# Token-shift stage: order of group 0's products and group 1's differences, and the queue of the vector loads

## The chip, the core and the metric
The kernel runs on one core of one Trainium2 chip. The metric is the device time of one execution in microseconds (us), from the core's first to its last instruction with what lies around them. Times of single instructions are from one profiled execution. Engines are written as in the rows: PE is TensorE's matmul, PEld its weight load, DVE VectorE, ACT ScalarE, POOL GpSimd, SP the sync engine; a q behind the name (SPq, POOLq) is the engine's instruction queue.

## What is computed
The reference takes x (2 x 1024 x 256) and a condition row and computes, in float32: a mixture of experts with 8 experts, two for each token, plus a shared expert; an RWKV time mix ("attention") on its output; a condition layer; and a second mixture of experts with 16 experts. The change lies at the start of the time mix, with xx the difference to the token before:

```
xx  = xshift - x
xxx = x + xx * time_maa_x
m   = tanh(xxx @ time_maa_w1)            # four low-rank parts of 32 columns
m   = einsum('btfl,flc->fbtc', m, time_maa_w2)
xf  = x + xx * (time_maa_f + m_f)        # for f in w, k, v, r
r, k, v = xr @ W_r, xk @ W_k, xv @ W_v
ww  = time_decay + tanh(xw @ time_decay_w1) @ time_decay_w2
w   = exp(-exp(ww))
```

Its x is (shared + routed) / 3 of the first mixture.

## The kernel before
The kernel is one program in stages: router, shared expert, 39 expert slots of the first mixture (to about 227 us), the stage `mix_and_project` (about 228 to 358 us), the recurrence with the second router (to about 625 us), 47 expert slots of the second mixture, and the combination. `mix_and_project` is a block of its own: all engines start it together, and the instructions of the next part stand behind its end.

The stage treats the 1024 positions of both sequences in NI = 4 groups i of W = 256 positions, 512 columns for both sequences together. For each group:

- GpSimd gathers each token's two expert rows from HBM (`gather(i)`, L904): 4 tiles of 128 tokens, 2 gathers each, into 4 pairs of buffers `gb`. For i > 0 it first waits for the sum that used the buffer in group i - 1.
- VectorE sums the rows with their gates and the shared expert's (`sums(i)`, L930 and L933).
- TensorE turns the sums to columns (job "turn", L819), and ScalarE copies them to `qT` (`token_columns(i)`, L864).
- VectorE makes xx (L938) and xxx (L944) in `differences(i)`. It waits there for both column copies of the group.
- TensorE makes the mixing product (job "mix", L824) and ScalarE its tanh (L875).
- TensorE makes eight shift products (job "shift", L829), in the order of `SHIFT_ORDER`, which is r, k, w, v. For each of the four, VectorE runs a "pass": two shifts out of PSUM (L969) and an addition over both halves (L975), about 2.58 us.
- TensorE multiplies the shifted inputs for r and k (L837), for the decay (job "low", L842) and v (L848), and later the decay's second product (job "dec", L854). ScalarE copies r and k (L883), takes the tanh of the decay (L889) and its exponential (L892). VectorE copies v (L952) and bounds the rates (L958).

What sets the order. TensorE's instructions follow the list `jobs`. Job n writes PSUM bank n modulo 6 (BANKS = 6), and waits until the result of job n - 6 has been taken out. Before, the list begins with turn of group 0 (jobs 0, 1), mix 0 (2), eight shifts of group 0 (3 to 10), turn of group 1 (11, 12), mix 1 (13), r and k of group 0 (14 to 17), eight shifts of group 1 (18 to 25), turn of group 2 (26, 27), low, v and dec of group 0 (28 to 32), mix 2 (33), and so on. ScalarE's order is written out by hand in the same sense. VectorE's order is `sums(0)`, `differences(0)`, and for each group i: `sums(i + 1)`, four passes of group i, `differences(i + 1)`, then v and rates of group i - 1.

Nine vectors of the parameters (mixing weights, decay, norm weights, bonus) are loaded as 18 rows (`vec_rows`, L910) on GpSimd's queue between the gathers of group 0 and those of group 1. TensorE turns them (L808) behind the turn jobs of group 0, and ScalarE copies them to `vec` (L870) behind the column copies of group 0. VectorE waits for `vec` ahead of `differences(0)`. The sync queue loads eight weights (L797 to L800), and TensorE waits for all of them ahead of mix 0.

Of the kernel before, what the change touches and what calls it, by code (L numbers as in the profile page):

```python
# [13 lines left out]
P = 128  # L14
# [3 lines left out]
KC = D // P  # L18
# [687 lines left out]
def mix_and_project(nc, d, t):  # L706


    NI = 4
# [8 lines left out]
    with ExitStack() as ctx:  # L718
# [30 lines left out]
        for i in range(NI + 1):  # L749
            jobs += [("mix", i)] if i < NI else []  # L750
            jobs += [(x, i - 1, c) for x in "rk" for c in range(KC)] if i else []
            jobs += [("shift", i, f, c) for f in SHIFT_ORDER for c in range(KC)] if i < NI else []
            jobs += [("turn", i + 1, b) for b in range(B)] if i + 1 < NI else []
            jobs += [("low", i - 1), ("v", i - 1, 0), ("v", i - 1, 1), ("dec", i - 1, 0), ("dec", i - 1, 1)] if i else []
# [39 lines left out]
        @block.sync  # L794
        def _(sp):
            for name, cols in (("maa_w1", maa1), ("W_r", wr), ("W_k", wk), ("W_v", wv), ("decay_w1", dw1)):
                sp.dma_start(cols[:], d[name].rearrange("(k p) n -> p k n", p=P)).then_inc(ld, 16)  # L797
            sp.dma_start(maa2[:], d["maa_w2"].rearrange("f l c -> (f l) c")).then_inc(ld, 16)
            sp.dma_start(dw2[0:DEC, :], d["decay_w2"]).then_inc(ld, 16)
            sp.dma_start(dw2[DEC:DEC + 1, :], d["decay"].unsqueeze(0)).then_inc(ld, 16)  # L800

        @block.tensor
        def _(pe):
            for n, job in enumerate(jobs):
                kind, i = job[0], job[1]
                if n == B:
                    pe.wait_ge(vec_in, 16 * len(names))
                    nc.tensor.transpose(pv[:, 0:len(names) * KC], vec_rows[:],  # L808
                                        t["ident"][0:len(names) * KC, 0:len(names) * KC]).then_inc(vec_turned, 1)
                    pe.wait_ge(ld, 16 * 8)  # L810
                if n >= BANKS:
# [46 lines left out]
        def _(act):  # L858
# [8 lines left out]

            token_columns(0)
            act.wait_ge(vec_turned, 1)
            nc.scalar.activation(vec[:], pv[:, 0:len(names) * KC], ACT.Copy).then_inc(vec_ready, 1)  # L870
            act.wait_ge(vec_ready, 1)
            for i in range(NI + 1):
                if i < NI:
                    arrived(act, ("mix", i))
                    nc.scalar.activation(mix[i % 2][:], bank(("mix", i))[:], ACT.Tanh).then_inc(mix_ready, 1)  # L875
                if i == 0:
                    token_columns(1)
                    continue
                g = i - 1
                for x, store in (("r", t["r_all"]), ("k", t["k_all"])):  # L880
                    for c in range(KC):
                        arrived(act, (x, g, c))
                        nc.scalar.activation(chunks_of(store, g, c),  # L883
                                             bank((x, g, c))[:].rearrange("p (b j x) -> p b j x", b=B, x=CH),
                                             ACT.Copy).then_inc(rk_ready, 1)
                if i + 1 < NI:
                    token_columns(i + 1)
# [8 lines left out]
        def _(pool):  # L896
# [9 lines left out]

            gather(0)
            for n, name in enumerate(names):
                src = d[name].rearrange("h i -> (h i)") if name == "faaaa" else d[name]
                pool.dma_start(vec_rows[n * KC:(n + 1) * KC, :], src.rearrange("(k p) -> k p", p=P)).then_inc(vec_in, 16)  # L910
            gather(1)
            for i in range(2, NI):
                gather(i)
# [4 lines left out]
        def _(dve):  # L918
# [44 lines left out]
            for i in range(NI):  # L963
                if i + 1 < NI:
                    sums(i + 1)
                for n, f in enumerate(SHIFT_ORDER):
# [8 lines left out]
                    nc.vector.tensor_tensor(s, s, token_cols(i, 0), ALU.add).then_inc(shifted_ready, 1)  # L975
                if i + 1 < NI:
                    differences(i + 1)
# [1027 lines left out]
```

## Time and profile before

| | us |
|---|---|
| median of 3 runs (lowest, highest) | 1001.05 (998.41, 1002.56) |
| the profiled execution | 1004.06 |
| its span, first to last instruction | 1002.4 |
| TensorE matmul busy in the span | 855.2 (85%) |
| VectorE busy | 398.5 (40%) |
| ScalarE busy | 318.1 (32%) |
| GpSimd busy | 256.0 (26%) |
| mean granted TensorE clock | 0.929 of full |

The busy shares are means over stages with different limits. Within 228 to 358 us they say little, as the engines take turns in waiting for each other, so that stretch is read from its timeline and its waits. Timelines give the start of an instruction (or of a merged run of like ones), its duration, the engine, the line of the kernel, output and inputs by name, and in brackets how long the engine had been idle before it and what ended that. `pw` are the six PSUM banks.

### The profile page before, as it was taken

What the parts mean: (1) busy time and instruction counts of PE and PEld (TensorE: products, weight loads), DVE (VectorE), ACT (ScalarE), POOL (GpSimd) and SP (SyncE); (2) the same over time, 40 slices, a digit from 0 to 9 for tenths busy, and PEclk for the clock granted to TensorE, in tenths of its full rate; (3) what the DMA queues carried; (4) which work ended last, traced back from release to release, by engine and by line L of the source; (5) the groups of instructions that cost most, each with busy time, mean ns of one, the idle gap of its engine ahead of it and who ended that gap; (6) DMA issues with size and microseconds to landing.
All of it is one profiled execution on the core that took longest, in us unless ns stands there. A gap on an engine that the chain in (4) does not pass through costs nothing.

```text
span 1002.4 us, 15243 instructions
## 1 busy us (share of the span) xinstructions
PE 855.2 (85%) x4837; PEld 692.4 (69%) x4837; DVE 398.5 (40%) x1174; ACT 318.1 (32%) x847; POOL 256.0 (26%) x487
## 2 busy tenths in 40 slices
PE   6499989982599989899998783699999999999990
PEld 5355569871244455677777663699999999999990
DVE  0523324333776455777777846011111111111115
ACT  2011112210122245566665427132323223232320
POOL 1078102227510020222223220122222232322210
PEclk9999979995788989999999975799999999999995
DMA  7261039984200020000000002899999999999947
GB/s 260 101 243 63 0 93 336 348 293 125 76 26 1 0 65 1 1 6 11 12 11 17 12 9 77 325 354 336 342 350 333 356 332 357 334 348 334 339 167 262
DMA packets 76108, 176.82 MB, mean 176 GB/s; under 512 B 17967, under 2 KB 46978, under 8 KB 64034
## 3 DMA queue, kind: packets, MB, share of 16 engines
q1 hardware_dynamic: 64146, 148.38, 41.4%
q0 software_dynamic: 9744, 25.84, 7.4%
q10 hardware_dynamic: 2176, 2.10, 0.6%
q8 instruction: 19, 0.31, 0.1%
q14 instruction: 23, 0.19, 0.1%
HBM read 151.51 MB, written 24.77 MB: 176 GB/s over the span
## 4 chain that ended last, share of the span: by engine, by line
PE 43%; DVE 6%; ACT 6%; DMA 4%; issue 3%; POOL 1%; SPq 1%; DVEq 0%; POOLq 0%; ACTq 0%
PE b_yp L533 16%; PE b_hp L524 16%; PE wkv_pm L1165 4%; DMA b_xr<-tokens,b_token 2%; DVE wkv_A L1576 2%; PE wkv_pa L1187 2%; ACT wkv_rp L1384 2%; PE b_tp L513 1%; ACT wkv_left L1436 1%; PE wkv_pz L1202 1%; ACT wkv_yn L1422 1%; PE wkv_pf L1224 1%; PE wkv_py L1247 1%; DMA both<-picked 1%; ACT wkv_rfull L1431 1%
## 5 line engine op out<-in xcount | busy, mean ns | idle before, releaser
L563 ACT ACTIVATE b_hT<-b_hp,b_ba 128x128 f32<-128x128 f32 x376 | 102.3, 383 | 244.8 <-PE b_hp L524 244.8
L524 PEld LDWEIGHTS b_hp<-b_xT,b_wa 128*128 128x128 f32 x1504 | 176.5, 193 | 4.1 <-issue 1.8
L524 PE MATMUL b_hp<-b_xT,b_wa 128*128 128x128 f32 x1504 | 177.0, 276 | 1.2 <-DVE b_xT L574 1.2
L533 PE MATMUL b_yp<-b_wb,b_hT 128*128 128x256 f32 x752 | 169.9, 379 | 0.0
L533 PEld LDWEIGHTS b_yp<-b_wb,b_hT 128*128 128x128 f32 x752 | 139.3, 190 | 17.0
L624 POOL DMA_INDIRECT picked<-b_yo,b_dest x47 | 46.7, 994 | 248.9 <-DVE b_token L593 223.4
L574 DVE COPY b_xT<-b_tp 128x256 f32<-128x256 f32 x47 | 20.0, 425 | 160.6 <-PE b_tp L513 160.6
L583 DVE TENSOR_TENSOR b_yo<-b_yp,b_bb 128x256 f32<-128x256 f32 x47 | 20.0, 425 | 146.7 <-PE b_yp L533 146.7
L1165 PE MATMUL wkv_pm<-span,rate 128*128 128x512 f32 x128 | 62.4, 618 | 3.4 <-ACT wkv_right L1366 2.0
L1576 DVE COPY_PREDICATED wkv_A<-pick,wkv_pa 128x256 f32<-128x256 int32 x80 | 44.1, 551 | 41.4 <-PE wkv_pa L1187 39.2
L630 POOL DMA_INDIRECT b_xr<-tokens,b_token x47 | 45.6, 970 | 45.2 <-DVE b_token L593 31.2
L1504 POOL TENSOR_TENSOR wkv_newton<-wkv_seed 128x4 f32<-128x4 f32 x48 | 11.5, 240 | 164.8 <-DVE wkv_seed L1627 162.2
L1187 PEld LDWEIGHTS wkv_pa<-wkv_rp,wkv_kq 128*128 128x128 f32 x384 | 46.4, 192 | 5.7 <-issue 5.7
L524 PEld LDWEIGHTS a_hp<-a_xT,a_wa 128*128 128x128 f32 x312 | 41.4, 199 | 10.4 <-DVE a_xT L574 3.4
L1187 PE MATMUL wkv_pa<-wkv_rp,wkv_kq 128*128 128x128 f32 x384 | 48.1, 275 | 0.0
L524 PE MATMUL a_hp<-a_xT,a_wa 128*128 128x128 f32 x312 | 44.1, 287 | 3.9 <-DMA a_wb<-in_W2e 2.7
L617 POOL DMA_DIRECT2D outs<-a_yo x39 | 21.1, 542 | 99.3 <-DVE a_yo L581 99.3
L201 POOL DMA_INDIRECT rows<-x_tok,a_row x32 | 31.2, 974 | 52.6 <-POOLq L309 43.1
L533 PE MATMUL a_yp<-a_wb,a_hT 128*128 128x256 f32 x156 | 40.9, 386 | 0.0
L1165 PEld LDWEIGHTS wkv_pm<-span,rate 128*128 128x128 f32 x128 | 22.5, 198 | 25.0 <-issue 15.9
L248 PE MATMUL hp<-xT,w 128*128 x64 | 32.0, 624 | 9.0 <-DVEq L273 9.0
L267 ACT ACTIVATE sig<-hp 128x512 f32<-128x512 f32 x16 | 9.6, 597 | 84.8 <-PE gp L248 84.8
(301 smaller groups left out, 1310.7 us busy)
## 6 DMA issues: line engine op xcount, KB each, us to landing
b_wa<-in_W SPq DMA_DIRECT2D x47, 1024.0 KB
b_wb<-in_W SPq DMA_DIRECT2D x47, 1024.0 KB
a_wa<-in_W1e SPq DMA_DIRECT2D x39, 256.0 KB, 3.6
a_wb<-in_W2e SPq DMA_DIRECT2D x39, 256.0 KB, 4.5
b_bb<-in_b SPq DMA_DIRECT2D x47, 128.0 KB
rows<-zero SPq DMA_DIRECT2D x1, 4992.0 KB, 22.0
a_xr<-rows SPq DMA_DIRECT2D x39, 128.0 KB, 4.1
outs<-a_yo POOLq DMA_DIRECT2D x39, 128.0 KB, 4.2
```

Of the source, the lines that this page charges most:

```text
L201: pool.indirect_dma_start(d["rows1"], bass.IndirectOffsetOnAxis(t["a_row"][:, k, tt:tt + 1], 0), t["x_tok"][:, tt, :], None).then_inc(rows ...
L248: last = nc.tensor.matmul(o[:, c % 2, :], w[:, k, c * P:(c + 1) * P], t["xT"][:, k, bass.ds(g * (GT * P), GT * P)], start=(k == 0), stop=( ...
L524: last = nc.tensor.matmul(hp[b % 2][:, c // 4, c % 4, :], wa[b][:, k, c * P:(c + 1) * P], xT[b][:, k, :], start=(k == 0), stop=(k == KC - 1))
L533: last = nc.tensor.matmul(yp[b % 2][:, 0:D], hT[b][:, c, :], wb[b][:, c, :], start=(c == 0), stop=(c == C - 1))
L563: last = nc.scalar.activation(hT[b][:, c, :], hp[b % 2][:, c // 4, c % 4, :], ACT.Relu, bias=ba[b][:, c:c + 1])
L617: pool.dma_start(outs[bass.ds(s, 1), :, :].rearrange("s p c -> (s p) c"), yo[b][:]).then_inc(stored[b], 16)
L624: pool.indirect_dma_start(outs, bass.IndirectOffsetOnAxis(dest[b][:, 0:1], 0), yo[b][:], None).then_inc(stored[b], 16)
L630: pool.indirect_dma_start(xr[b][:], None, d["tokens2"], bass.IndirectOffsetOnAxis(token[b][:, 0:1], 0)).then_inc(rows_in[b], 16)
L1165: nc.tensor.matmul(pm[s % 2][:], rate[:, B * c + b, kk * P:(kk + 1) * P], span[:, side, :], start=True, stop=True).then_inc(masks_done, 1)
L1187: last = nc.tensor.matmul(pa[u % 2][:, place_l, c * CH:(c + 1) * CH], keys, rp[par][:, l, c * B + b].rearrange("p h n -> p (h n)"), start= ...
L1384: last = nc.scalar.activation(rp[par][hs, some, :, h, :], rd[hs, some.start - 1:some.stop - 1].rearrange("p l (q n) -> p l q n", q=Q), ACT ...
L1576: ins = nc.vector.copy_predicated(A[b][:].rearrange("p h (n s m) -> p h n s m", s=2, m=m)[:, :, :, 1, :], pick[:, l, :].bitcast(I32).rearr ...
```

## The change
Four edits, all in `mix_and_project`:

1. In `jobs`, for i = 1 alone, the four products of r and k of group 0 stand ahead of mix 1 instead of behind it: they are jobs 13 to 16 and mix 1 is job 17. ScalarE's order follows: copies of r and k of group 0, then the tanh of mix 1.
2. VectorE makes `differences(1)` behind the second pass of group 0 instead of behind the fourth. `differences(2)` and `differences(3)` stay where they were.
3. The nine vector loads stand at the head of the sync queue, ahead of the weights, instead of on GpSimd's queue, where `gather(1)` now follows `gather(0)` directly.
4. TensorE turns the vectors first of all, and ScalarE copies them ahead of the column copies of group 0.

No arithmetic is added or removed.

```diff
--- before.py
+++ after.py
@@ -747,8 +747,9 @@
 
         jobs = [("turn", 0, b) for b in range(B)]
         for i in range(NI + 1):
-            jobs += [("mix", i)] if i < NI else []
-            jobs += [(x, i - 1, c) for x in "rk" for c in range(KC)] if i else []
+            products = [(x, i - 1, c) for x in "rk" for c in range(KC)] if i else []
+            mixing = [("mix", i)] if i < NI else []
+            jobs += products + mixing if i == 1 else mixing + products
             jobs += [("shift", i, f, c) for f in SHIFT_ORDER for c in range(KC)] if i < NI else []
             jobs += [("turn", i + 1, b) for b in range(B)] if i + 1 < NI else []
             jobs += [("low", i - 1), ("v", i - 1, 0), ("v", i - 1, 1), ("dec", i - 1, 0), ("dec", i - 1, 1)] if i else []
@@ -793,6 +794,9 @@
 
         @block.sync
         def _(sp):
+            for n, name in enumerate(names):
+                src = d[name].rearrange("h i -> (h i)") if name == "faaaa" else d[name]
+                sp.dma_start(vec_rows[n * KC:(n + 1) * KC, :], src.rearrange("(k p) -> k p", p=P)).then_inc(vec_in, 16)
             for name, cols in (("maa_w1", maa1), ("W_r", wr), ("W_k", wk), ("W_v", wv), ("decay_w1", dw1)):
                 sp.dma_start(cols[:], d[name].rearrange("(k p) n -> p k n", p=P)).then_inc(ld, 16)
             sp.dma_start(maa2[:], d["maa_w2"].rearrange("f l c -> (f l) c")).then_inc(ld, 16)
@@ -803,10 +807,11 @@
         def _(pe):
             for n, job in enumerate(jobs):
                 kind, i = job[0], job[1]
-                if n == B:
+                if n == 0:
                     pe.wait_ge(vec_in, 16 * len(names))
                     nc.tensor.transpose(pv[:, 0:len(names) * KC], vec_rows[:],
                                         t["ident"][0:len(names) * KC, 0:len(names) * KC]).then_inc(vec_turned, 1)
+                if n == B:
                     pe.wait_ge(ld, 16 * 8)
                 if n >= BANKS:
                     pe.wait_ge(*taken_by(jobs[n - BANKS]))
@@ -865,24 +870,35 @@
                                          bank(("turn", i, b))[:].rearrange("p (k w) -> p k w", w=W), ACT.Copy,
                                          scale=1.0 / 3.0).then_inc(q_ready, 1)
 
-            token_columns(0)
-            act.wait_ge(vec_turned, 1)
-            nc.scalar.activation(vec[:], pv[:, 0:len(names) * KC], ACT.Copy).then_inc(vec_ready, 1)
-            act.wait_ge(vec_ready, 1)
-            for i in range(NI + 1):
-                if i < NI:
-                    arrived(act, ("mix", i))
-                    nc.scalar.activation(mix[i % 2][:], bank(("mix", i))[:], ACT.Tanh).then_inc(mix_ready, 1)
-                if i == 0:
-                    token_columns(1)
-                    continue
-                g = i - 1
+            def mixed(i):
+                arrived(act, ("mix", i))
+                nc.scalar.activation(mix[i % 2][:], bank(("mix", i))[:], ACT.Tanh).then_inc(mix_ready, 1)
+
+            def receptances_and_keys(g):
                 for x, store in (("r", t["r_all"]), ("k", t["k_all"])):
                     for c in range(KC):
                         arrived(act, (x, g, c))
                         nc.scalar.activation(chunks_of(store, g, c),
                                              bank((x, g, c))[:].rearrange("p (b j x) -> p b j x", b=B, x=CH),
                                              ACT.Copy).then_inc(rk_ready, 1)
+
+            act.wait_ge(vec_turned, 1)
+            nc.scalar.activation(vec[:], pv[:, 0:len(names) * KC], ACT.Copy).then_inc(vec_ready, 1)
+            token_columns(0)
+            act.wait_ge(vec_ready, 1)
+            for i in range(NI + 1):
+                if i == 0:
+                    mixed(0)
+                    token_columns(1)
+                    continue
+                g = i - 1
+                if i == 1:
+                    receptances_and_keys(0)
+                    mixed(1)
+                else:
+                    if i < NI:
+                        mixed(i)
+                    receptances_and_keys(g)
                 if i + 1 < NI:
                     token_columns(i + 1)
                 arrived(act, ("low", g))
@@ -904,12 +920,7 @@
                         pool.indirect_dma_start(gb[q][:, k, :], None, d["outs1"],
                                                 bass.IndirectOffsetOnAxis(t["a_row"][:, k, tile:tile + 1], 0)).then_inc(got[q], 16)
 
-            gather(0)
-            for n, name in enumerate(names):
-                src = d[name].rearrange("h i -> (h i)") if name == "faaaa" else d[name]
-                pool.dma_start(vec_rows[n * KC:(n + 1) * KC, :], src.rearrange("(k p) -> k p", p=P)).then_inc(vec_in, 16)
-            gather(1)
-            for i in range(2, NI):
+            for i in range(NI):
                 gather(i)
             for used in t["used"]:
                 pool.sem_clear(used)
@@ -973,7 +984,9 @@
                     s = shifted[i % 2][f][:].rearrange("p k b w -> p (k b) w")
                     dve.wait_ge(moved, 8 * i + 2 * n + 2)
                     nc.vector.tensor_tensor(s, s, token_cols(i, 0), ALU.add).then_inc(shifted_ready, 1)
-                if i + 1 < NI:
+                    if i == 0 and n == 1:
+                        differences(1)
+                if 0 < i < NI - 1:
                     differences(i + 1)
                 if i:
                     values(i - 1)
```

## Rows read from the trace of the kernel before

**Rows 1.** Chain that ended last: start us, us, what; stage's end
```profile
362.50 5.47 DMA cw_br<-in_br
```

**Rows 2.** Waits of VectorE, 226 to 350: total us, times, longest
```profile
DVE shifted L969 <- PE pw L829: 21.4, 3, 8.6
DVE res L930 <- DMA gb<-outs,a_row: 13.5, 7, 6.3
```

**Rows 3.** Timeline of group 0's start: start us, us, engine, line, operation
```profile
227.94 0.39 SPq L797 DMA_DIRECT2D maa<-in_maa_w  x1
...
231.54 0.48 SPq L800 DMA_DIRECT2D dw<-in_decay  x1
232.57 0.95 POOL L904 DMA_INDIRECT gb<-outs,a_row  x1 [0.30 <-issue]
...
235.97 0.48 DVE L930 SCALAR_TENSOR_TENSOR res<-gb,a_gate,acc 128x256 f32<-128x256 f32 x1
...
238.56 0.58 POOL L910 DMA_DIRECT2D vec_rows<-in_maa_x  x1
...
242.21 0.60 ACT L864 ACTIVATE qT<-pw 128x512 f32<-128x512 f32 x1 [3.86 <-PE pw L819]
...
243.43 1.02 POOL L904 DMA_INDIRECT gb<-outs,a_row  x1 [0.30 <-issue]
...
244.77 1.24 DVE L938 TENSOR_TENSOR xx<-qT 128x1024 f32<-128x1024 f32 x1 [3.34 <-ACT vec L870]
...
247.60 3.75 PE L824 MATMUL pw<-xxx,maa 128*128 128x512 f32 x4 [3.09 <-DVE xxx L944]
```

**Rows 4.** Tile gb, the gathers
```profile
DMA to landing us min/median/max: 2.7/2.8/4.9
```

**Rows 5.** Tile vec_rows, the vectors
```profile
DMA to landing us min/median/max: 1.6/1.6/2.0
```

**Rows 6.** Timeline of group 0's shifts
```profile
251.46 0.60 ACT L875 ACTIVATE mix<-pw 128x512 f32<-128x512 f32 x1 [6.72 <-PE pw L824]
...
255.18 0.48 DVE L930 SCALAR_TENSOR_TENSOR res<-gb,a_gate,acc 128x256 f32<-128x256 f32 x1 [1.54 <-DMA gb<-outs,a_row]
...
256.10 1.41 DVE L969 SCALAR_TENSOR_TENSOR shifted<-pw,vec,xx 128x512 f32<-128x512 f32 x2
...
258.68 1.40 DVE L969 SCALAR_TENSOR_TENSOR shifted<-pw,vec,xx 128x512 f32<-128x512 f32 x2
...
261.49 0.60 ACT L864 ACTIVATE qT<-pw 128x512 f32<-128x512 f32 x1 [0.25 <-PE pw L819]
...
269.23 3.42 PE L824 MATMUL pw<-xxx,maa 128*128 128x512 f32 x4 [7.78 <-DVE xxx L944]
```

**Rows 7.** Timeline, products of group 0 and shifts of group 1
```profile
272.49 3.60 PE L837 MATMUL pw<-shifted,wr 128*128 128x512 f32 x8
...
279.45 3.94 PE L829 MATMUL pw<-mix,maa 32*128 32x512 f32 x16
...
280.61 1.61 DVE L969 SCALAR_TENSOR_TENSOR shifted<-pw,vec,xx 128x512 f32<-128x512 f32 x2 [7.86 <-PE pw L829]
```

**Rows 8.** Windows: stretch, us, busy us (count), PEclk, DMA share, GB/s
```profile
232.00:233.00 1.00, 0.00 (x0) 0.00 (x0) 0.00 (x0) 0.00 (x0) 0.70 (x2) 0.50 1.08 352
...
250.00:252.00 2.00, 1.36 (x2) 0.00 (x0) 0.97 (x2) 0.54 (x1) 1.70 (x2) 0.57 0.43 123
...
272.00:273.00 1.00, 1.00 (x4) 0.52 (x3) 0.72 (x2) 0.31 (x1) 0.69 (x2) 0.91 0.32 102
...
292.00:294.00 2.00, 2.00 (x10) 1.67 (x9) 1.97 (x4) 0.38 (x1) 0.00 (x0) 0.83 0.00 0
```

**Rows 9.** Timeline of group 1, low product and mixing 2
```profile
286.77 3.67 PE L842 MATMUL pw<-shifted,dw 128*64 128x512 f32 x4 [1.26 <-DVE shifted L969]
...
296.78 1.88 PE L824 MATMUL pw<-xxx,maa 128*128 128x512 f32 x4
```

## The prediction

> **What bounds the kernel now.** The page comes first: TensorE is the busiest engine over the whole span, but the change touches only one stage, from about 228 to 358 us, so shares of the whole say little about it. The chain of waits shows what a gain there is worth. At the stage's end the sync engine issues the loads of the next part, and from 362.50 TensorE waits for the last of them [rows 1]. Nothing of the next part starts before the stage ends, and the chain runs on from there to the end of the kernel. So a microsecond saved at the end of this stage is a microsecond of the kernel, and one saved inside it counts only as far as it reaches the end.
>
> Inside the stage I read the waits of VectorE [rows 2]: it stood 21.4 us, in three pieces, waiting for TensorE's shift products, and 13.5 us for the gathered rows. The timeline says how these alternate. In group 0, VectorE is the late one: tanh of the first mixing product starts at 251.46, but VectorE is at the sums of group 1, which stand ahead of the shifts of group 0 and wait for gathers, until 256.10 [rows 6]. Then it runs 4 passes of 2.58 us (256.10 to 258.68 is one) and only then the differences of group 1, so that TensorE starts mixing product 1 at 269.23 after 7.78 us of idleness. From there TensorE is the late one: mixing 1, then r and k of group 0, then shift products of group 1 at 279.45, for which VectorE waits [rows 7]. From group 1 on the order is unchanged by the edit, so the start of VectorE's first shift of group 1, 280.61, is the checkpoint: what it gains, the stage gains, but for the clock.
>
> **Part 1: vectors on the sync queue.** Nine small loads leave GpSimd's queue, where they took 238.56 to 243.43, 4.87 us, ahead of the gathers of group 1 [rows 3]. Those gathers start 4.87 us earlier. Each waits for the sum that frees its buffer; the last sum of group 0 is over before its column copy at 242.21 [rows 3], and its buffer's gathers come up at about 246, so they pass freely. The last sum of group 1, which waited for its gather until 255.18, begins at 250.31, and VectorE is free for the first shift at 251.23 in place of 256.10 [rows 6]. On the sync queue seven issues lie between 227.94 and 231.54 [rows 3], 0.51 each, so nine cost 4.6 us. Two things queue behind them. First, the weights: they are all issued by 236.6, and TensorE wants them for mixing product 0, about 245.6; that cover of 9 us hides them, and past it each microsecond would cost one. Second, the vectors themselves: issued by 232.6, and at most 2.0 to land on GpSimd's queue [rows 5] (the trace has no such load on the sync queue; even 5 us would do), they are there before both first tiles of group 0 are summed. Their transposition and ScalarE's copy, now first, lie beside that wait. Differences 0 therefore wait only for the second column copy, which ends at 242.81, and start at 242.84 instead of 244.77, 1.93 earlier [rows 3].
>
> The price is contention. The weights' burst moves from 228 to 232.5, that is from gathers 1 to 3 onto gathers 4 to 8 of group 0. The burst fills the engines (352 GB/s, share 1.08 [rows 8]), and the slowest gather took 4.9 us against a median of 2.8 [rows 4]. So the last gather of group 0, issued at about 237.6, just ahead of the first vector load, pays between nothing and 2.1 us. It now comes 5.1 us behind the burst's start, much as the fourth did before, issued at 232.57, 4.6 behind 227.94; that one had landed by 235.97, when its sum began without a wait [rows 3], at most 3.4 us after its issue. I take 0.4 us, and keep 0 and 2.1 for the range. A gain (the first gathers land earlier) doesn't count, as the sums end with the last.
>
> The Trainium skill ("Trainium Kernel Development and Optimization", Key Constraints) says that transfers issued from different engines share the same 16 DMA engines, and that spreading them only saves issue time. By it, the 4.87 us are saved as issue time alone and the data still pay on the shared engines, which speaks against this part; the sum by its dearest case would be 1.7 us poorer, as in rival (b).
>
> **Part 2: where group 0's shifts start.** Mixing product 0 starts at 245.64 + 0.4; tanh followed 3.86 after the start (247.60 to 251.46 [rows 3, 6]), so it runs from 249.9 to 250.5, and shift products start 0.05 later. The first shift on VectorE follows TensorE's by 1.16 at the full clock (279.45 to 280.61 [rows 7]), and by an estimate of 2.0 at the half one. That gives 251.7 to 252.6, later than the 251.23 of the sums; I take 252.1. Gain here: 4.0.
>
> **Part 3: differences of group 1 in mid group.** They move from behind pass 4 to behind pass 2, which starts at 254.7. They need ScalarE's second column copy of group 1, whose transposition waits for a bank that pass 2 frees: from pass 2's start (258.68) to the end of that copy (261.49 + 0.60) it took 3.41 us [rows 6], at the half clock; by an estimate 2.7 at the full one. VectorE is done with pass 2 after 2.58, so the new wait stalls it for 0.1 to 0.9 us, and passes 3 and 4 are queued behind it. Differences start at 258.0 and take 2.6 (1.24 + 1.42, slightly overlapped [rows 3]), so pass 3 starts at 260.6. What waits for that: the jobs share six banks in turn. r's first product (job 13) takes the bank of pass 3's first shift (job 7), so it can't start before 261.4 though its data are ready long before; k's first waits likewise for pass 4, about 263.9, which is hidden behind r.
>
> **Part 4: the products ahead of mixing 1.** TensorE runs r and k of group 0 (3.60 from 272.49, and k as long again, 6.86 in all at the full clock [rows 7]) and then mixing 1 (1.88 at the full clock [rows 9]): 8.8 us. It starts after some 3.5 us of idleness, counted from the transpositions of pass 2. Mixing 0 and 1 both met the half level, 1.2 GHz, after their gaps. Slices granted 0.57, 0.91 and 0.83 [rows 8] hold the rises back to full; with 0.5 before and 1.0 after, these lie at 251.7, 272.2 and 292.7. That is 4.1, 2.95 and 5.9 us behind the start of work (247.60, 269.23, 286.77 [rows 3, 6, 9]). A stretch at half speed loses half of itself: 1.5 to 3.0, I take 2.15. Mixing 1 ends at 272.3. In the old order tanh lay behind r and k; now nothing covers it: 0.60 + 0.1, so shift products start at 273.0 and VectorE at 274.1, against 280.61. **Gain: 6.5 us.** The sums of group 2 end by 269.5 and are hidden. The swap by itself (products first) doesn't gain here: the same five jobs run on TensorE either way, and the uncovered tanh costs 0.7. The gain is that of the earlier sums and the earlier differences.
>
> **After that** groups 1 to 3 keep their order and come 6.5 earlier, with the clock as the unknown. Group 1 took 10.0 us from its low product to mixing 2 (286.77 to 296.78 [rows 9]), 5.9 of it at half, so a dip that falls away gives 2.9, and a new one in group 3 takes as much. I take no change.
>
> **Sum.** Profiled span 1002.4 - 6.5 = 995.9, and with the 1.66 around it (1004.06 - 1002.4) 997.6 for a profiled execution. That one lay 3.0 above the median of the three runs, 1001.05; on the median the forecast is 994.5.
>
> **The rivals.**
> (a) The clock helps: it stays full through r, k and mixing 1, which gives 2.15, and pass 2's copy comes 0.7 earlier: 991.7; with group 1's dip gone as well, 988.8. For it: the gap before r is only some 3.5 us. Against: mixing 0 and 1 met the half clock.
> (b) Much is given back: the last gather of group 0 pays 2.1 instead of 0.4, and the clock rises after 5.9: 994.5 + 1.7 + 0.8 = 997.0; with a new dip in group 3, 999.9. For it: the burst does fill the engines. Against: the fourth gather's price.
> (c) Slower: the clock doesn't rise in r, k and mixing 1 of group 0, since bank waits now stand ahead of them. At half these take 17.2 (2 x 6.86 + 3.42 [rows 6]) and not 10.95, 6.2 lost; if group 1 stays at half too, the 4.1 us that it ran at full double, 4.1 more: 994.5 + 10.3 = 1004.8. It turns into a loss where 8.65 us are lost to the clock, that is from 17.3 us at half behind 261.4 beyond what group 1 has now. Against: all three stretches in the rows rose within 5.9.
> (d) The change doesn't do what it says: bank waits hold r, k and mixing 1 so far back that only the 4.0 of part 2 are left: 997.0. For it: job 13 does wait for pass 3. Against: the wait ends at 261.4, 7.8 ahead of 269.23.
>
> **How the numbers follow.** Forecast 0.62, (a) 0.14, (b) 0.12, (d) 0.08, (c) 0.04. The forecast's own spread (clock 1.5 to 3.0, stall 0.1 to 0.9, contention, the spread of runs) is 992 to 997. The range takes in part of (a), (d) and most of (b): 990.5 to 999.0. A measurement of this kernel tells about 0.5%, 5.0 us, from no change, so the bound is 996.0: above it lie (b), (d) and the upper end of the forecast. Faster 0.67, same 0.30, slower 0.03.
>
> **What would show each step.** Gathers of group 1 starting at 238.6 and the last sum of group 1 at 250.3; the copy of the vectors ahead of the first column copy; VectorE's first shift at 252; a short wait before differences 1, near 258; r's first product at 261.4, released by VectorE's pass 3; tanh 1 behind the last k copy near 272; VectorE's first shift of group 1 at 274. Wrong would be: a wait of TensorE for the weights at mixing 0, a last gather of group 0 landing past 242.5, r starting well before 261, or the stage ending outside 349 to 354 with the checkpoint at 274.

## The result and the profile after

| | before | after |
|---|---|---|
| median of 20 runs each, us | 1002.78 | 996.11 |
| ratio, 95% interval | | 0.994 (0.9919 to 0.996) |
| span of the profiled execution | 1002.4 | 994.9 |
| stage, from its first sync instruction to the next part's | 130.07 | 125.89 |
| the same start to the checkpoint (VectorE's first shift of group 1) | 52.67 | 49.13 |

By the ratio the changed kernel is 0.6% faster, 6.0 us, with 4.0 to 8.1 as the interval. The three runs of before that stood ahead of the prediction had 1001.05 as their median; the twenty have 1002.78. Two profiles of the changed kernel show a gain in the stage of 4.2 and 4.3 us (the second is run e8_same below). The profiled spans differ by 7.5 us, but 4.0 of that lie ahead of the stage: it starts at 223.97 instead of 227.94 [rows 3], although nothing was edited there. So from here on times in the stage are offsets from its first sync instruction (for before, subtract 227.94).

The timeline of the changed kernel's group 0, up to the sums of group 1 (columns as in [rows 3]):

```profile
223.97 0.33 SPq L799 DMA_DIRECT2D vec_rows<-in_maa_x  x1
...
226.41 0.26 SPq L799 DMA_DIRECT2D vec_rows<-in_faaaa  x1
226.71 0.40 SPq L801 DMA_DIRECT2D maa<-in_maa_w  x1
...
228.49 0.19 ACT L886 ACTIVATE vec<-pv 128x18 f32<-128x18 f32 x1 [9.14 <-PE pv L812]
...
234.55 0.48 DVE L941 SCALAR_TENSOR_TENSOR res<-gb,a_gate,acc 128x256 f32<-128x256 f32 x1 [4.21 <-DMA gb<-outs,a_row]
234.86 1.00 POOL L920 DMA_INDIRECT gb<-outs,a_row  x1 [0.30 <-issue]
...
237.34 0.48 DVE L941 SCALAR_TENSOR_TENSOR res<-gb,a_gate,acc 128x256 f32<-128x256 f32 x1
237.43 1.22 POOL L920 DMA_INDIRECT gb<-outs,a_row  x1 [0.30 <-DVE res L944]
...
240.21 1.66 POOL L920 DMA_INDIRECT gb<-outs,a_row  x1 [0.30 <-issue]
...
242.64 3.75 PE L829 MATMUL pw<-xxx,maa 128*128 128x512 f32 x4 [3.56 <-DVE xxx L955]
...
246.50 0.60 ACT L875 ACTIVATE mix<-pw 128x512 f32<-128x512 f32 x1 [6.78 <-PE pw L829]
...
247.73 0.48 DVE L941 SCALAR_TENSOR_TENSOR res<-gb,a_gate,acc 128x256 f32<-128x256 f32 x1 [1.59 <-DMA gb<-outs,a_row]
```

The nine vector loads took 0.30 us each on the sync queue (223.97 to 226.41 are eight steps), not 0.51, so the weights' burst began 2.7 behind the stage's start instead of 4.6. The copy of the vectors is done long before the column copies. Both answer to [rows 3]. What went otherwise is the second sum, which starts at 10.6 behind a late gather. It was 8.03 in [rows 3]. The last sum of group 0 starts at 13.37, against 12.48 before. The slowest gather now landed after 5.3 us, against 4.9 in [rows 4]:

```profile
DMA to landing us min/median/max: 2.7/2.8/5.3
```

Mixing 0 started at 18.67 (before 19.66), and the gathers of group 1 started 4.6 us earlier (10.89 against 15.49), but did not keep their pace. Most gather instructions take 0.95 us; of the eight of group 1, four took 1.22, 1.66, 1.14 and 1.01, so that the last one was issued 3.45 us earlier than before and not 4.6. They did not wait for a sum: the idle time ahead of each is the usual 0.30, at 237.43 too, where the row names VectorE's sum; the one that frees that buffer is the second, over at 235.6. Why they took longer is not shown. The last sum starts at 23.76 instead of 27.24, 3.5 earlier.

The timeline from the first shifts on (it answers to [rows 6, 7, 9]):

```profile
249.26 0.75 DVE L980 SCALAR_TENSOR_TENSOR shifted<-pw,vec,xx 128x512 f32<-128x512 f32 x1 [0.52 <-PE pw L834]
...
250.96 0.75 DVE L980 SCALAR_TENSOR_TENSOR shifted<-pw,vec,xx 128x512 f32<-128x512 f32 x1 [0.96 <-PE pw L834]
...
252.89 1.40 DVE L980 SCALAR_TENSOR_TENSOR shifted<-pw,vec,xx 128x512 f32<-128x512 f32 x2
...
256.40 1.22 DVE L949 TENSOR_TENSOR xx<-qT 128x1024 f32<-128x1024 f32 x1 [0.85 <-ACT qT L869]
...
258.99 1.40 DVE L980 SCALAR_TENSOR_TENSOR shifted<-pw,vec,xx 128x512 f32<-128x512 f32 x2
...
259.79 6.25 PE L842 MATMUL pw<-shifted,wr 128*128 128x512 f32 x8 [4.06 <-DVE shifted L980]
...
269.31 1.88 PE L829 MATMUL pw<-xxx,maa 128*128 128x512 f32 x4
...
271.23 0.60 ACT L875 ACTIVATE mix<-pw 128x512 f32<-128x512 f32 x1 [1.12 <-PE pw L829]
...
273.10 1.61 DVE L980 SCALAR_TENSOR_TENSOR shifted<-pw,vec,xx 128x512 f32<-128x512 f32 x2 [5.20 <-PE pw L834]
...
279.26 3.28 PE L847 MATMUL pw<-shifted,dw 128*64 128x512 f32 x4 [1.26 <-DVE shifted L980]
...
287.76 1.88 PE L829 MATMUL pw<-xxx,maa 128*128 128x512 f32 x4
...
349.86 0.89 SPq L1134 DMA_DIRECT2D cw_cond_col<-in_cond  x2
```

In pass 1 the two shifts no longer follow one another: 25.29 and 26.99, each waiting for its product. Pass 2 starts at 28.92, differences 1 at 32.43, pass 3 at 35.02, and r at 35.82, 0.80 behind pass 3's start. Tanh 1 starts at 47.26, and the checkpoint is 49.13. The slices (columns as in [rows 8]) show why pass 1 was slow: the clock stayed at 1.2 GHz until about 41.

```profile
245.97:247.97 2.00, 1.25 (x4) 0.72 (x6) 0.41 (x2) 0.60 (x1) 1.47 (x2) 0.50 0.33 86
249.97:251.97 2.00, 2.00 (x9) 0.70 (x4) 1.01 (x3) 0.00 (x0) 1.70 (x2) 0.50 0.38 104
261.97:263.97 2.00, 2.00 (x3) 0.70 (x3) 1.97 (x3) 0.36 (x1) 0.00 (x0) 0.50 0.00 0
263.97:265.97 2.00, 2.00 (x5) 0.81 (x4) 1.93 (x5) 0.24 (x1) 0.55 (x1) 0.76 0.00 0
```

VectorE's waits (as [rows 2]) are hardly smaller in sum, though the stage is shorter: the wait for shift products has five pieces now instead of three.

```profile
DVE shifted L980 <- PE pw L834: 20.2, 5, 8.6
DVE res L941 <- DMA gb<-outs,a_row: 12.1, 5, 4.6
```

### The profile page after: what moved, and what is told of

Same layout as the page of the kernel before. It is cut to its first block, busy times and chain, and to the rows that moved or that the text cites. A ratio compares the mean times of both kernels' runs of the same rounds, so it can differ in the third digit from the quotient of the medians.

```text
span 994.9 us, 15243 instructions
## 1 busy us (share of the span) xinstructions
PE 856.7 (86%) x4837; PEld 693.7 (70%) x4837; DVE 398.4 (40%) x1174; ACT 317.5 (32%) x847; POOL 252.4 (25%) x478
## 4 chain that ended last, share of the span: by engine, by line
PE 43%; ACT 6%; DVE 6%; DMA 5%; issue 3%; POOL 1%; DVEq 0%; POOLq 0%; ACTq 0%
PE b_yp L533 15%; PE b_hp L524 14%; PE wkv_pm L1178 4%; DMA b_xr<-tokens,b_token 4%; PE wkv_pa L1200 2%; DVE wkv_A L1589 2%; ACT wkv_rp L1397 1%; PE wkv_pz L1215 1%; ACT wkv_left L1449 1%; PE b_tp L513 1%; ACT wkv_yn L1435 1%; PE wkv_pf L1237 1%; PE wkv_py L1260 1%; DVE sum L695 1%; DVE sum L700 1%
## 5 line engine op out<-in xcount | busy, mean ns | idle before, releaser
L920 POOL DMA_INDIRECT gb<-outs,a_row x32 | 32.5, 1015 | 20.9 <-DVE res L944 10.3
```

The costliest lines, as they stand in the source:

```text
L920: pool.indirect_dma_start(gb[q][:, k, :], None, d["outs1"], bass.IndirectOffsetOnAxis(t["a_row"][:, k, tile:tile + 1], 0)).then_inc(got[q] ...
```

## The experiments

All are the changed kernel with parts undone or added. "The swap" is r and k of group 0 ahead of mixing 1, "differences 1" are `differences(1)`, and "the burst" is the weights' loads on the sync queue. A "pass 2" column splits the path to the checkpoint: up to pass 2 the gathers, sums and the clock decide; behind it, the order of jobs and differences. Whole times are ratios to before, run beside it.

| kernel | pass 2 | from there to the checkpoint | checkpoint | stage | ratio, 95% interval |
|---|---|---|---|---|---|
| before | 30.74 | 21.93 | 52.67 | 130.07 | |
| after | 28.92 | 20.21 | 49.13 | 125.89 | 0.994 (0.9919 to 0.996) |
| e8_same, after again | 29.03 | 19.92 | 48.95 | 125.73 | 0.9943 (0.9918 to 0.9967) |
| e1_vectors | 26.96 | 22.75 | 49.71 | 128.32 | 1.0028 (1.0000 to 1.0056) |
| e10_vectors_again | 26.68 | 23.00 | 49.68 | 128.50 | 0.9984 (0.9952 to 1.0017) |
| e5_order_only | 30.73 | 21.66 | 52.39 | 130.87 | 1.0012 (0.9988 to 1.0037) |
| e3_no_swap | 27.00 | 19.08 | 46.08 | 124.87 | 0.9954 (0.9924 to 0.9985) |
| e2_no_mid | 26.51 | 17.14 | 43.65 | 122.18 | 0.9947 (0.9924 to 0.9969) |
| e11_no_mid_again | 29.02 | 16.84 | 45.86 | 122.74 | 0.9933 (0.9906 to 0.996) |
| e4_weights_late | 26.39 | 19.86 | 46.25 | 123.77 | 0.9962 (0.9936 to 0.9988) |
| e6_warm | 27.08 | 17.58 | 44.66 | 119.70 | 0.9888 (0.9853 to 0.9923) |
| e7_no_mid_warm | 26.26 | 16.28 | 42.54 | 115.46 | 0.9889 (0.9854 to 0.9923) |
| e9_all | 26.32 | 16.82 | 43.14 | 118.29 | 0.986 (0.9829 to 0.9891) |
| e12_late_warm | 26.42 | 14.87 | 41.29 | 117.29 | 0.9889 (0.9831 to 0.9948) |

The whole time scatters by more than most of these differences. In the profiles, what comes behind the stage took between 638.0 (e1_vectors) and 649.6 us (e3_no_swap), with no order by the edits (644.4 before, 645.0 after). So the stage is read from the profiles, and the whole only from its interval.

**The vectors alone.** The change without the swap and without the differences in mid group (ScalarE's order follows):

```diff
-            jobs += products + mixing if i == 1 else mixing + products
+            jobs += mixing + products
...
-                    if i == 0 and n == 1:
-                        differences(1)
-                if 0 < i < NI - 1:
+                if i < NI - 1:
```

> The vectors go on the sync queue and are turned first; the order of products and differences is that of before. All offsets are from the stage's first sync instruction to VectorE's first shift of group 1 (52.7 us before, 49.1 after). Theory: in the changed kernel the early sums bring less than the 4.0 us of my step, because TensorE makes group 0's shift products at the half clock and pass 1 of VectorE has to wait for them (3.6 us instead of 2.6). Then the vectors alone leave pass 2 at 28.9, differences 1 end at 39.3, and the checkpoint is 50.7: 2.0 of the 3.5 us. Rival: the early sums bring 4.0 us by themselves and the other edits cost; then 48.7. Total against before: 2 us (theory) or 4 us (rival) faster.

Checkpoint 49.71, and the stage 1.75 us shorter. But the way there wasn't that of the theory: pass 2 came at 26.96, 3.8 ahead of before, as my step had said (26.8 in offsets), and the rest took 22.75. The clock had risen by 22 here, and pass 1 took 2.58:

```profile
250.09 1.40 DVE L976 SCALAR_TENSOR_TENSOR shifted<-pw,vec,xx 128x512 f32<-128x512 f32 x2
...
252.67 1.40 DVE L976 SCALAR_TENSOR_TENSOR shifted<-pw,vec,xx 128x512 f32<-128x512 f32 x2
```

(timeline, and below it the slices of e1_vectors)

```profile
247.71:249.71 2.00, 1.31 (x9) 1.22 (x12) 0.51 (x2) 0.60 (x1) 1.70 (x2) 1.00 0.36 115
...
251.71:253.71 2.00, 1.40 (x5) 0.45 (x5) 2.00 (x3) 0.00 (x0) 1.60 (x2) 1.00 0.49 131
```

So neither description fits in full. The early sums do bring their 4 us where the clock is up, and behind them 0.8 to 1.1 is given back: mixing 1 started at 37.51, and the clock rose 4.6 us behind it, against 2.95 in before. The same kernel again:

> The vectors alone once more, nothing edited: its first profile had a stage 1.75 us shorter than before (checkpoint 49.7 against 52.7), but its whole time was 2.6 us longer in the median. Theory: the stage gains 2 to 3 us and the whole times differ by what the other stages scatter; then the whole lies between 4 us below before and 2 above, and the checkpoint at 49 to 50.5. Rival: something behind the stage pays for the vectors' move; then the whole is above before again by 2 us or more.

The stage agreed (128.50), and the whole time came out at 0.9984. The rival, a payment behind the stage, is not borne out, but the two ratios are 0.4% apart, and with intervals of this width nothing smaller can be said of the vectors alone.

**The order alone.** The change with the vectors on GpSimd's queue, turned and copied behind the columns, as before:

```diff
-            for i in range(NI):
+            gather(0)
+            for n, name in enumerate(names):
...
+                pool.dma_start(vec_rows[n * KC:(n + 1) * KC, :], src.rearrange("(k p) -> k p", p=P)).then_inc(vec_in, 16)
+            for i in range(1, NI):
                 gather(i)
```

> Vectors on GpSimd's queue and turned after the first columns, as before; products ahead of mixing 1 and differences in mid group as in the change. Theory: the late gathers of group 1 keep pass 1 at 28.2; the order then gives pass 3 at 36.8, r at 37.6 and a checkpoint of 50 to 51, about 2 us faster than before. Rival: without early sums the order gains nothing, as the products wait for banks anyway: checkpoint 52.7.

Checkpoint 52.39, ratio 1.0012: nothing gained, where the theory had 50 to 51. This run also had the half clock all through group 0, as its slice shows, and yet its pass 2 started at 30.73, like that of before at the full clock, with 2.58 for pass 1 (slice, then timeline, of e5_order_only):

```profile
253.73:255.73 2.00, 1.21 (x3) 0.53 (x3) 1.97 (x4) 0.00 (x0) 1.43 (x2) 0.50 0.31 82
```

```profile
253.88 1.40 DVE L980 SCALAR_TENSOR_TENSOR shifted<-pw,vec,xx 128x512 f32<-128x512 f32 x2
...
256.46 1.40 DVE L980 SCALAR_TENSOR_TENSOR shifted<-pw,vec,xx 128x512 f32<-128x512 f32 x2
...
261.02 1.22 DVE L949 TENSOR_TENSOR xx<-qT 128x1024 f32<-128x1024 f32 x1 [1.90 <-ACT qT L865]
```

That is the clue to the changed kernel. Where the gathers of group 1 are late, TensorE has until 28.15 for its shift products, and even at half speed they are there. The early gathers take that cover away. Behind pass 2 the half clock did cost here: differences 1 waited 1.90 us for the column copy (0.85 in the changed kernel), and pass 3 started at 37.88, 1.1 behind the theory. So this run doesn't say what the order alone gives with the clock of before.

**The changed kernel again**, with no edit.

> The changed kernel once more, nothing edited, for a second profile. Its first profile had the half clock from 14 to 41 us behind the stage's start, while the vectors alone and the kernel without the swap had the full one from about 22 to 29. Theory: pass 1 of 3.6 us and the late pass 2 (28.9) belong to that one execution; here the clock rises in or behind mixing 0, pass 1 takes 2.6, pass 2 starts at 27.0, r at 34, and the checkpoint is 47 to 48. Rival: something in the changed kernel itself holds the clock down in group 0; then pass 2 starts at 28.9 again and the checkpoint is 49.

Timeline of e8_same:

```profile
254.47 1.40 DVE L980 SCALAR_TENSOR_TENSOR shifted<-pw,vec,xx 128x512 f32<-128x512 f32 x2
```

Pass 2 at 29.03, as in the first profile: the rival's number. The half clock held until about 27. e11_no_mid_again, another order with the same head, had 29.02 with a half clock, while e2_no_mid, the same kernel as that, had 26.51 with a rise at 22. So it goes both ways in one and the same kernel, and of the theory this is left: with the early gathers, pass 2 comes at 26.3 to 27.1 where the clock has risen by about 22, and at 29.0 where it has not. The three late ones are those in which mixing 0 started latest (18.67 to 18.79, the others 17.63 to 18.42). But the start of mixing 0 alone doesn't decide it: before and e5_order_only both start it at 19.66, and the clock rose 4.1 us behind it in the one and not until 44.6 in the other. What else holds it down, or whether it is chance, is not shown.

**The clock by itself.** Matmuls on an unused bank where TensorE stands idle. They are extra work and no result uses them:

```diff
+                if job in (("mix", 0), ('r', 0, 0),):
+                    for _ in range(2):
+                        nc.tensor.matmul(idle[:], t["ident"][:], t["x_tok"][:, 0:2, :].rearrange("p a c -> p (a c)"),
+                                         start=True, stop=True)
```

> The changed kernel with two matmuls of 128x128 by 128x512 on an unused bank ahead of mixing 0 and two more ahead of the first r product, where TensorE stands idle: no result uses them. Theory: the clock is what the forecast missed. With it at full, mixing 0 is up to 1.8 us shorter, pass 1 takes 2.6 instead of 3.6, the wait ahead of differences 1 shrinks from 0.85 to 0.2, and r, k and mixing 1 take 8.8 instead of 11.4: checkpoint 43.5 to 46, slices of these stretches granted 1.00. Rival: VectorE's own sums and the gathers set group 0, and the clock is secondary: checkpoint within 1 us of 49.1 though the clock is full.

Timeline and slices of e6_warm:

```profile
243.78 1.98 PE L834 MATMUL pw<-xxx,maa 128*128 128x512 f32 x4 [0.55 <-DVE xxx L960]
...
252.44 1.40 DVE L985 SCALAR_TENSOR_TENSOR shifted<-pw,vec,xx 128x512 f32<-128x512 f32 x2
```

```profile
247.36:249.36 2.00, 1.35 (x10) 0.47 (x4) 0.44 (x2) 0.00 (x0) 1.64 (x2) 1.00 0.41 102
261.36:263.36 2.00, 2.00 (x6) 0.89 (x5) 1.97 (x3) 0.88 (x2) 0.00 (x0) 1.00 0.00 0
```

Mixing 0 took 1.98 us instead of 3.75, pass 2 started at 27.08, and the rest took 17.58 instead of 20. Checkpoint 44.66, stage 119.70, 6.0 and 6.2 us shorter than in the two profiles of the change. From 32 to 64 behind the stage's start no slice was below 1.00. The ratio, 0.9888, lies below the change's interval, though its own (to 0.9923) still touches it. Pass 2 comes 1.8 and 1.9 us earlier than in the changed kernel, of the 3.0 and 2.8 by which its checkpoint was later than forecast. The clock is thus the larger part of what the forecast missed.

**Without the differences in mid group, swap kept.**

```diff
-                    if i == 0 and n == 1:
-                        differences(1)
-                if 0 < i < NI - 1:
+                if i < NI - 1:
```

> The changed kernel with differences 1 back behind the fourth pass; the products of group 0 still ahead of mixing 1. Theory: the differences in mid group (2.6 us, and 0.85 of waiting for the column copy) stand ahead of pass 3, whose bank the first r product needs, so taking them out lets r start 3.5 us earlier, at 32.3; mixing 1 stands behind r and k and needs the differences only at 41.8, when they are done (39.3). Checkpoint 45.6, 3.5 us earlier than with the whole change. Rival: the mid-group differences are what gains, and without them mixing 1 is late again: checkpoint 50 or later, as with the vectors alone.

Timeline of e2_no_mid:

```profile
253.39 1.40 DVE L980 SCALAR_TENSOR_TENSOR shifted<-pw,vec,xx 128x512 f32<-128x512 f32 x2
...
256.76 6.70 PE L842 MATMUL pw<-shifted,wr 128*128 128x512 f32 x8 [1.26 <-DVE shifted L980]
...
261.12 1.22 DVE L949 TENSOR_TENSOR xx<-qT 128x1024 f32<-128x1024 f32 x1
...
266.74 1.88 PE L829 MATMUL pw<-xxx,maa 128*128 128x512 f32 x4
...
270.53 1.61 DVE L980 SCALAR_TENSOR_TENSOR shifted<-pw,vec,xx 128x512 f32<-128x512 f32 x2 [3.07 <-PE pw L834]
```

r starts at 29.88, only 0.8 behind pass 3 and 3.4 behind pass 2, and differences 1 at 34.24. Mixing 1 stands behind k and takes them without a wait. From pass 2 to the checkpoint it is 17.14, 3 us less than with the whole change. The rival is out, and a second profile says the same:

> The changed kernel with differences 1 behind the fourth pass once more, nothing edited. Theory: r starts at 30 to 32 and the checkpoint stays at 43.5 to 46, 3 us or more ahead of both profiles of the whole change (49.1, 49.0); whole time 7 to 9 us below before. Rival: the first profile was a lucky phase of the clock; checkpoint 47 to 49, whole time 6 us below before.

16.84 from pass 2 on, although this time pass 2 was late (29.02). The whole times don't show this gain: 0.9947 and 0.9933 cannot be told from the change's 0.994 and 0.9943.

**Without the swap, differences in mid group kept.** ScalarE's order follows.

```diff
-            jobs += products + mixing if i == 1 else mixing + products
+            jobs += mixing + products
```

> The changed kernel with mixing 1 ahead of the products of group 0 again; differences 1 stay in mid group. Theory: the same five jobs run from 35.8 on, all released by pass 3's bank, but tanh is hidden behind r and k: checkpoint 48.4, 0.7 us earlier than with the whole change. Rival: the swap is what brings the gain, as products can fill TensorE's wait; then the checkpoint is 50 or later.

Timeline of e3_no_swap:

```profile
252.00 1.40 DVE L976 SCALAR_TENSOR_TENSOR shifted<-pw,vec,xx 128x512 f32<-128x512 f32 x2
...
255.24 1.23 DVE L945 TENSOR_TENSOR xx<-qT 128x1024 f32<-128x1024 f32 x1 [0.58 <-ACT qT L869]
...
258.63 3.78 PE L829 MATMUL pw<-xxx,maa 128*128 128x512 f32 x4 [4.06 <-DVE shifted L976]
...
271.08 1.61 DVE L976 SCALAR_TENSOR_TENSOR shifted<-pw,vec,xx 128x512 f32<-128x512 f32 x2 [4.35 <-PE pw L834]
```

The checkpoint is 46.08 and not the 48.4 of the theory, as pass 2 came at 27.00. From pass 2 on it is 19.08, against 19.92 and 20.21: the swap costs 0.8 to 1.1 beside the mid-group differences. The theory had 0.7 for the tanh that is no longer hidden.

**The weights behind the gathers.** TensorE waits for the first two ahead of mixing 0 and for the other six ahead of r.

```diff
+            sp.dma_start(maa1[:], d["maa_w1"].rearrange("(k p) n -> p k n", p=P)).then_inc(ld_mix, 16)
+            sp.dma_start(maa2[:], d["maa_w2"].rearrange("f l c -> (f l) c")).then_inc(ld_mix, 16)
+            sp.wait_ge(got[B * TB - 1], 64)
```

> The changed kernel with only the two mixing weights (256 KB) behind the vectors on the sync queue; the other six loads wait until the last gather of group 1 has landed, and TensorE waits for them ahead of r. Theory: the burst of weights costs group 0's gathers about 1 us, more than the 0.4 of my step: without it the sums of group 0 end at 13.4 instead of 13.9 to 14.3, the gathers of group 1 go out without a wait, and mixing 0 starts at 17.7 or 17.8 instead of 18.4 to 18.7; checkpoint up to 1 us earlier than in the second profile of the changed kernel. Rival: the gathers' own rate sets both; mixing 0 at 18.4, checkpoint the same.

Timeline of e4_weights_late:

```profile
238.96 0.48 DVE L946 SCALAR_TENSOR_TENSOR res<-gb,a_gate,acc 128x256 f32<-128x256 f32 x1 [1.52 <-DMA gb<-outs,a_row]
...
244.27 3.54 PE L834 MATMUL pw<-xxx,maa 128*128 128x512 f32 x4 [3.56 <-DVE xxx L960]
...
249.40 0.38 SPq L805 DMA_DIRECT2D wr<-in_W_r  x1
```

The last sum of group 0 starts at 12.44 instead of 13.37 and 13.44, and mixing 0 at 17.75 instead of 18.67 and 18.79. Against these two profiles the burst costs 0.9 to 1.0 us. But with the burst in place the start of the last sum scatters. Over the nine profiles that have the early vectors and the burst it lies between 12.42 and 13.44, with 13.05 as the mean; the earliest is that of e7_no_mid_warm, whose head differs only by unused matmuls behind the sums:

```profile
237.25 0.48 DVE L945 SCALAR_TENSOR_TENSOR res<-gb,a_gate,acc 128x256 f32<-128x256 f32 x1
```

Over the three without the burst (this run, e9_all, e12_late_warm) it is 12.44, 12.43 and 12.54. So the burst costs between nothing and 1.0 us, 0.6 in the mean. What it delays every time is the second sum: 9.98 to 10.58 with it, 7.51 to 7.64 without. From pass 2 on nothing changes (19.86). The earlier pass 2 of this run (26.39) is mostly the clock's, which had risen by 22.

**Together.** Differences behind pass 4, swap kept, unused work ahead of mixing 0 and of two low products:

```diff
+                for _ in range({("mix", 0): 2, ("low", 0): 1, ("low", 1): 1}.get(job, 0)):
+                    nc.tensor.matmul(idle[:], t["ident"][:], t["x_tok"][:, 0:2, :].rearrange("p a c -> p (a c)"),
+                                     start=True, stop=True)
```

> The changed kernel with differences 1 behind the fourth pass, and with unused matmuls of 128x128 by 128x512 where TensorE stands idle: two ahead of mixing 0, one ahead of the low product of groups 0 and 1. Theory: both gains add, as one is VectorE's order and the other TensorE's clock: checkpoint 41 to 42.5, no slice at the half clock behind 50 us, stage 116 to 119 us, the whole 12 us below before. Rival: with the early r there is hardly an idle gap left and the unused work only delays; stage 122 us as without it.

Checkpoint 42.54, stage 115.46, 14.6 us shorter than before. The whole shows 11 of them (0.9889), no more than e6_warm's. In the stage the gains add: 10.4 us below the change's first profile, where the two apart gave 3.7 (e2_no_mid) and 6.2 (e6_warm). Up to the checkpoint they don't: from pass 2 on it took 16.28, where 3.1 and 2.6 less than 20.21 would be 14.5, as the clock was at half until 34.0, under most of r. With the weights late as in e4_weights_late, and unused work also ahead of group 1's transpositions (the edit against e7_no_mid_warm):

```diff
-                for _ in range({("mix", 0): 2, ("low", 0): 1, ("low", 1): 1}.get(job, 0)):
+                for _ in range({("mix", 0): 2, ("turn", 1, 0): 2, ("low", 0): 1, ("low", 1): 1}.get(job, 0)):
```

> The kernel with differences 1 behind the fourth pass, the weights late, and unused matmuls of 128x128 by 128x512: two ahead of mixing 0, two ahead of the transpositions of group 1, one ahead of the low product of groups 0 and 1. Theory: what the last version still lost was the half clock from 27 to 34 us under r and k; work ahead of the transpositions keeps it full, r and k take 6.9 instead of 9.1, checkpoint 40 to 41, stage 113 to 114 us, the whole 12 to 14 us below before. Rival: r and k are held by the banks of passes 3 and 4 and not by the clock (pass 4's second shift ends at 32.8), so a faster r only waits: checkpoint 42, stage 115.

Timeline of e9_all:

```profile
257.05 3.60 PE L851 MATMUL pw<-shifted,wr 128*128 128x512 f32 x8
...
267.71 1.61 DVE L989 SCALAR_TENSOR_TENSOR shifted<-pw,vec,xx 128x512 f32<-128x512 f32 x2 [2.75 <-PE pw L843]
```

r and k run at full speed, but they start at 32.48: the added work ran at half speed itself and pushed the transpositions back. What was won in one place was paid in the other, so the checkpoint was 43.14 instead of 40 to 41, and dips in later groups came on top, stage 118.29. Its whole ratio is the lowest all the same, 0.986, and doesn't touch the change's interval; against e7_no_mid_warm it is not told apart. Without that piece (the edit against e9_all):

```diff
-                for _ in range({("mix", 0): 2, ("turn", 1, 0): 2, ("low", 0): 1, ("low", 1): 1}.get(job, 0)):
+                for _ in range({("mix", 0): 2, ("low", 0): 1, ("low", 1): 1}.get(job, 0)):
```

> The last combined version without the unused work ahead of group 1's transpositions: differences 1 behind the fourth pass, weights late, two unused matmuls ahead of mixing 0 and one ahead of the low product of groups 0 and 1. Theory: ahead of the transpositions that work ran at the half clock and delayed them (columns copied at 33.3 instead of 29.6, r at 32.5 instead of 29.6), so without it r starts at 29.6 and the checkpoint is 41.5 to 42.5, stage 115 to 116 us, whole time 1.1 to 1.5% below before. Rival: the delay was repaid by the full clock under r and k; then checkpoint 43 or later and a stage of 118 us or more.

Timeline of e12_late_warm:

```profile
267.69 1.61 DVE L989 SCALAR_TENSOR_TENSOR shifted<-pw,vec,xx 128x512 f32<-128x512 f32 x2 [0.80 <-PE pw L843]
```

Checkpoint 41.29, the earliest of all, and a stage of 117.29, not the 115 to 116 of the theory; the clock dipped at 45, 69 and 93. This version, e7_no_mid_warm and e9_all all beat the kernel before; against the change only the interval of e9_all lies wholly below.

## Why the prediction was right, and where it wasn't

The whole time lay in the range and near the number: 996.1 against 994.5, 0.6% faster against 0.65%. The profile says that this agreement is partly luck. The checkpoint gained 3.5 and 3.7 us, not 6.5, and the stage 4.2 and 4.3. That is nearer to the 4.0 of rival (d), though not for its reason, the bank waits ahead of r: r started 2.4 and 2.2 us later than forecast, but pass 2 was late by as much, and from pass 2 to r it took 6.9 and 6.6 us where the forecast had 6.7.

- **Part 1, the gathers' start**: right in kind. They start 4.6 earlier against 4.87 forecast. The last sum starts 3.5 us earlier, not 4.9, as four gather instructions took longer than 0.95 us; in e8_same, at 22.62, it was 4.6. It didn't matter here, since VectorE's first shift waited for TensorE in both profiles (0.52 and 1.77).
- **Part 1, contention**: right in kind, a little too small. I took 0.4 us between bounds of 0 and 2.1; it is 0.6 in the mean of the profiles, between nothing and 1.0, and 0.9 to 1.0 in the two of the changed kernel. The comparison with one gather of before rested on an issue rate of 0.51 per vector load; they went at 0.30, so the burst met the second tile's gathers. The sentence of the Trainium skill ("Trainium Kernel Development and Optimization", Key Constraints) on the shared engines is borne out to that extent, and the 2.1 that I had taken as the dearest case was too dear.
- **Part 2, where the shifts start**: this is the step that failed. I let the half clock delay the first shift and then gave pass 1 its 2.58. With half-speed products the second shift waits too, and pass 1 took 3.63: pass 2 at 28.92 and 29.03 instead of 26.8, 2.2 late. Of that, 1.05 is pass 1; 0.6 is mixing 0, at 18.67 and 18.79 instead of 18.1; and 0.55 is the way from there to the first shift, 6.6 instead of 6.06, since I had taken the middle between the full and the half clock. I had read 2.58 off [rows 6], where the late gathers covered the products; e5_order_only shows that cover at half speed, and the other kernels that pass 2 comes at 26.3 to 27.1 once the clock is up.
- **Part 3**: right. The wait ahead of differences 1 is 0.85 (0.1 to 0.9 forecast), and r comes 0.80 behind pass 3's start, held by its bank.
- **Part 4**: near. r, k and mixing 1 took 11.44 and 11.47 against 10.9, with the rise about 5.2 us behind their start against 4.3; tanh to checkpoint took 1.87 against 1.8.
- **"The swap by itself does not gain"**: wrong as it was meant. It costs 0.8 to 1.1 beside the mid-group differences. But with the differences left at the end (e2_no_mid against e1_vectors) it gains 5.6 to 6.2 from pass 2 to the checkpoint, more than anything else in the change. I had counted the five jobs as the same either way, and missed that with mixing 1 last the differences need not be early at all, so pass 3 frees r's bank 3.5 us sooner.
- **After that**: the clock gave back 1.5 in group 1 (8.50 from low product to mixing 2, against 10.01) and took 0.9 in group 2 (9.84 against 8.97), within the 2.9 allowed.

Of the 6.0 us of the whole, the stage explains 4.2 to 4.3, which lies inside the interval (4.0 to 8.1). Whether the rest is more than scatter isn't settled.

## What to carry to other kernels

Two edits that each remove the same wait do not add. Here products ahead of mixing and differences in mid group both cured TensorE's 7.8 us of idleness, and the second one then stood in the way of the first. When a slow supplier is made faster, ask what it had covered: shift products at half speed cost nothing up to pass 2 behind late gathers, and 2 us behind early ones. Where a bank or buffer ring gates a job, look up whose release it waits for before moving anything in front of that release.

## What was not expected of the hardware

- The vector loads of 1 KB took 0.25 us of issue each on the sync queue, the weights 0.47 there, and the same vectors 0.5 on GpSimd's queue [rows 3].
- Unused matmuls in TensorE's idle gaps raised the granted clock and shortened the stage by 6.0 and 6.2 us against the two profiles of the change (e6_warm). Placed where the clock was low and a transposition queued behind them, they delayed it: the second column copy of group 1 ended at 33.3 in e9_all, against 31.0 in e12_late_warm, which differs in that piece alone, and 29.6 in e7_no_mid_warm.
